# Attention stages of a graph network: one gathered column of every fourth group moves from ScalarE's single-row DMAs to GpSimd's indirect DMAs

### Which function is being tuned?

```python
h = (x @ W.T).reshape(n, H, C)                      # H = 4, C = 16
a_src = jnp.einsum('nhc,hc->nh', h, a_s)
alpha = jax.nn.leaky_relu(a_src[src] + a_dst[dst] + a_edge, 0.2)
amax = jax.ops.segment_max(alpha, dst, num_segments=n)
ex = jnp.exp(alpha - amax[dst])
den = jax.ops.segment_sum(ex, dst, num_segments=n)
alpha = ex / den[dst]
out = jax.ops.segment_sum(alpha[:, :, None] * h[src], dst, num_segments=n)
```

### What was edited?

ScalarE's loads of indices and its single-row DMAs are gone from both attention edge stages, with their semaphore and VectorE's wait for it. GpSimd now gathers 21, 22, 22 and 22 columns in four groups: 31 more indirect DMAs in each layer. SyncE's column stays as it was.

```diff
@@ -286,14 +286,9 @@
     return q == 0
 
 
-def by_act(q):
-
-    return q == 2
-
-
 def tiles_of(q, last, whole):
 
-    return whole if last or not (alone(q) or whole == FEW and by_act(q)) else whole - 1
+    return whole if last or not alone(q) else whole - 1
 
 
 def tiles_before(q, i, last, whole):
@@ -1527,7 +1522,6 @@
     inputs_in = [sem(f"inputs_in{k}") for k in range(2)]
     gathered = m.gathered
     rows_in = sem("rows_in")
-    act_rows_in = sem("act_rows_in")
     used = [sem(f"used{k}") for k in range(2)]
     carries_ready = sem("carries_ready")
     laid_out = sem("laid_out")
@@ -1687,24 +1681,7 @@
                 act.wait_ge(inputs_in[k], 32 * (n + 1))
                 nc.scalar.activation(adst_s[:, :, 1:W], adst_in[k].rearrange("p g h -> p h g"), ACT.Copy).then_inc(laid_out, 1)
 
-            def load_act_idx(g):
-                act.dma_start(m.act_idx[:, :], row_v[bass.ds(g * G + FEW - 1, 1), :], allow_slow_non_contiguous=True).then_inc(m.act_idx_in, 16)
-
-            def numbers(lo, hi):
-                _, nodes = nc.values_load_multi_w_load_instructions(
-                    m.act_idx[0:1, lo:hi], engines=[mybir.EngineType.Activation], min_val=0, max_val=N - 1,
-                    skip_runtime_bounds_check_because="they are numbers of nodes")
-                return nodes
-
-            def fetch(lo, nodes):
-                for e, node in enumerate(nodes):
-                    act.dma_start(rows_g[2][lo + e:lo + e + 1, FEW - 1, :], m.att_table[bass.ds(node, 1), :]).then_inc(act_rows_in, 16)
-
-            def wait_act_idx(i):
-                act.wait_ge(m.act_idx_in, 16 * (i + 1 + layer * QUADS))
-                act.sem_inc(m.turn, 1)
-
-            def body(q, g, i, last=False, ahead=True):
+            def body(q, g, i, last=False):
                 k, n = q % 2, 2 * i + q // 2
                 act.wait_ge(scores_ready, g + 1)
                 act.wait_ge(scanned, g + 1)
@@ -1712,11 +1689,6 @@
                 nc.scalar.activation(by_head(factors), along(args[:, 0, :, :], 2, HC), ACT.Exp).then_inc(exps_ready, 1)
                 if not last:
                     lay_out(1 - k, g + 1, n + k)
-                busy = not last and (q < 2 or ahead and q == 3)
-                if busy:
-                    lo, mid, hi = ((64, 80, 96), (96, 128, 128), None, (32, 48, 64))[q]
-                    nodes = numbers(lo, hi)
-                    fetch(lo, nodes[0:mid - lo])
                 act.wait_ge(scanned, g + 2)
                 act.wait_ge(stored[k], 16 * (n + 1))
                 nc.scalar.activation(rows_out[k][:, :, ACC:ROW], maxima[k][:, :, 1:W].rearrange("p h g -> p g h"), ACT.Copy)
@@ -1724,28 +1696,9 @@
                                      ACT.Copy).then_inc(rows_ready, 1)
                 act.wait_ge(rows_ready, g + 1)
                 act.dma_start(out_v[:, bass.ds(g * G, G), :], rows_out[k]).then_inc(stored[k], 16)
-                if last:
-                    return
-                if busy:
-                    fetch(mid, nodes[mid - lo:hi - lo])
-                if q == 2 and ahead:
-                    wait_act_idx(i + 1)
-                    fetch(0, numbers(0, 32))
-                if q == 1 and ahead:
-                    load_act_idx(4 * i + 6)
-
             act.wait_ge(carries_ready, 1)
-            load_act_idx(2)
             lay_out(0, 0, 0)
-            wait_act_idx(0)
-            for lo in (0, 32):
-                fetch(lo, numbers(lo, lo + 32))
-            with act.Fori(0, QUADS - 1) as i:
-                for q in range(AHEAD):
-                    body(q, 4 * i + q, i)
-            for q in range(AHEAD):
-                body(q, 4 * (QUADS - 1) + q, QUADS - 1, ahead=False)
-            body(0, 4 * QUADS, QUADS, last=True)
+            run_quads(act, body)
             act.wait_ge(stored[0], 16 * (PAIRS + 2))
             act.wait_ge(stored[1], 16 * (PAIRS + 1))
 
@@ -1808,8 +1761,6 @@
                 dve.wait_ge(gathered[q], 16 * (tiles_before(q, i, last, FEW) + tiles_earlier(q, layer)))
                 if alone(q) and not last:
                     dve.wait_ge(rows_in, 16 * P * (i + 1))
-                if by_act(q) and not last:
-                    dve.wait_ge(act_rows_in, 16 * P * (i + 1))
                 by_edge = rows_g[q][:, 0:FEW, ACC:ROW].rearrange("p g h -> p h g")
                 by_pick = rows_g[q][:, FEW:G, 0:ACC].rearrange("p g (h c) -> p h g c", h=H)[:, :, :, C]
                 nc.vector.tensor_tensor(raw[:, :, 0:FEW], by_edge, edge_term[:, :, 0:FEW], ALU.add)
```

### What did one profiled run look like?

One profiled execution on the slowest core, in us unless ns is written; L12 is line 12 of the kernel. 1 busy time (PEld: TensorE's weight loads), 2 busy tenths in 40 slices (PEclk: granted clock), 3 DMA queues, 4 the chain that ended last, 5 costly groups with the idle time before them and its releaser, 6 DMA issues. The chain is left out here.

```text
span 11359.7 us, 211620 instructions
## 1 busy us (share of the span) xinstructions
PE 10297.5 (91%) x55427; PEld 5624.9 (50%) x55427; DVE 7879.1 (69%) x8347; ACT 2589.0 (23%) x2745; POOL 8304.7 (73%) x8728
## 2 busy tenths in 40 slices
PE   5999999989999579999999999936999999999993
PEld 3666666656665434444444444423444444444441
DVE  6766667764443258878878878834887887887884
ACT  2222222212222122222222222211222222222220
POOL 6777777767777667777777777757777777777775
PEclk9999999989999579999999999967999999999996
DMA  5333333323333122222222222211222222222222
GB/s 136 85 85 82 84 83 84 84 70 88 88 91 84 52 56 66 70 70 68 68 70 70 67 70 70 66 46 42 70 67 69 70 69 67 69 70 67 70 66 68
DMA packets 544250, 827.85 MB, mean 73 GB/s; under 512 B 342395, under 2 KB 347102, under 8 KB 533980
## 3 DMA queue, kind: packets, MB, share of 16 engines
q0 software_dynamic: 279008, 302.99, 15.8%
q10 hardware_dynamic: 84780, 342.13, 7.8%
q1 hardware_dynamic: 179568, 175.19, 6.9%
HBM read 462.56 MB, written 361.81 MB: 73 GB/s over the span
## 5 line engine op out<-in xcount | busy, mean ns | idle before, releaser
L1645 POOL DMA_INDIRECT stream<-att_table,idx x4030 | 3809.4, 945 | 1229.3 <-issue 1229.0
L866 POOL DMA_INDIRECT work<-relu_table,idx x2844 | 2691.0, 946 | 964.5 <-issue 865.1
L1645 POOL DMA_INDIRECT work<-att_table,idx x1346 | 1272.8, 946 | 453.5 <-issue 410.0
L909 PE MATMUL psum<-h_nodes,x_nodes 128*128 128x448 bf16 x6750 | 1431.7, 369 | 114.5 <-DVE x_nodes L1144 112.3
L1663 PE MATMUL psum<-h_nodes,dst_hi 128*128 128x476 bf16 x6000 | 1266.6, 365 | 36.5 <-DVE dst_hi L1775 36.5
L1663 PE MATMUL psum<-h_nodes,dst_lo 128*128 128x476 bf16 x6000 | 1264.0, 365 | 0.0
L1663 PE MATMUL psum<-h_nodes,one_hot 128*128 128x476 bf16 x6000 | 1258.5, 364 | 0.0
L909 PEld LDWEIGHTS psum<-h_nodes,x_nodes 128*128 128x128 bf16 x6750 | 685.4, 102 | 853.6 <-issue 332.6
L1144 DVE TENSOR_TENSOR x_nodes<-psum,pick_mask 128x448 f32<-128x448 f32 x250 | 155.7, 623 | 1292.5 <-PE psum L909 1292.3
L1836 DVE TENSOR_TENSOR_SCAN work<-work,psum 128x1768 f32<-128x1768 f32 x250 | 959.1, 3836 | 23.1 <-issue 0.5
L1663 PE MATMUL psum<-one_hot,dst_lo 128*128 128x476 bf16 x4500 | 954.6, 364 | 0.0
(11 more groups left out here) (290 smaller groups left out, 12324.7 us busy)
## 6 DMA issues: line engine op xcount, KB each, us to landing
edge_rows<-work ACTq DMA_DIRECT2D x250, 900.0 KB
stream<-att_table ACTq DMA_DIRECT2D x7936, 0.3 KB
work<-att_table SPq DMA_DIRECT2D x7936, 0.3 KB
stream<-in_edge_attr SPq DMA_DIRECT2D x125, 800.0 KB
edge_sums<-work ACTq DMA_DIRECT2D x125, 800.0 KB
stream<-att_table,idx POOLq DMA_INDIRECT x4030
work<-relu_table SPq DMA_DIRECT2D x3968, 0.2 KB
work<-relu_table,idx POOLq DMA_INDIRECT x2844
```

Of the source, the lines that this page charges most:

```text
L866: pool.indirect_dma_start(rows_g[q][:, t, :], None, m.relu_table, bass.IndirectOffsetOnAxis(m.idx[:, q, t:t + 1], 0)).then_inc(gathered[q] ...
L909: done = nc.tensor.matmul(ps_rows, hots[c][:, b, :], pieces[:, :, piece, :], start=b == 0 and piece == 0, stop=b == RUNS - 1 and piece == ...
L1645: pool.indirect_dma_start(rows_g[q][:, t, :], None, m.att_table, bass.IndirectOffsetOnAxis(m.idx[:, q, t:t + 1], 0)).then_inc(gathered[q], 16)
```

### How long did it take before?

| | |
|---|---|
| time, median of 3 (lowest to highest) | 11363.86 us (11362.4 to 11368.66) |
| the profiled execution: time, and span of its trace | 11361.51 us, 11359.7 us |
| busy share of the span: PE, DVE, ACT, POOL | 91%, 69%, 23%, 73% |
| single-row DMAs of ScalarE (`stream<-att_table`) | 7936 |
| single-row DMAs of SyncE (`work<-att_table`) | 7936 |
| mean granted TensorE clock | 0.945 |

### Faster or slower?

The edit cost 0.67% of the run time.

| | before | after |
|---|---|---|
| time, median (lowest to highest), 4 runs each | 11363.14 us (11362.4 to 11368.66) | 11440.75 us (11437.23 to 11441.59) |
| ratio to before, 95% interval | | 1.0067 (1.0049 to 1.0084) |
| span of the trace | 11359.7 us | 11435.4 us |

The forecast was 11440 us. The traces show that the gathers were priced rightly, and that the picture of the loop around them was partly wrong.

What follows compares the result with a forecast made beforehand. The prediction took GpSimd to bound both attention edge stages: 62 more gathers at 1.247 us add 77.3 us to 11363.9, giving 11441.2 us, with nothing back from ScalarE's removed DMAs. It predicted 11440 us, range 11424 to 11450 us.

Steps and rivals of the forecast that it cites:

- the price of a gather and the sum: GpSimd, both attention edge stages: 31 x 2 = 62 more gathers at 1.247 us each, +77.3 us, 11441.2 us in all.
- sparing ScalarE brings nothing at the end: Both edge stages: removing ScalarE's issuing of 7936 single-row DMAs makes its exponentials earlier but brings nothing.
- the end of a round is set by GpSimd's next gather: Edge-stage loop: GpSimd's next gather, not when ScalarE or VectorE is done, ends a round; 86 gathers take 107.3 us.
- the 5.65 us that VectorE waits for "gathered rows": Edge-stage loop: VectorE was said to wait for gathered rows, 5.65 us once in every four groups.
- second, 2.3 us behind: Edge-stage loop: TensorE passes a group in 26.26 us when not held up, 105.0 us for four, against GpSimd's 107.3.
- the credit: Gathers no longer sharing DMA engines with ScalarE's small packets: 1 or 2 ns off each of 5438, 5 to 10 us back.

### Why was the prediction right, and where its picture was wrong?

**The main cause.** An edge stage works off 125 groups of columns; GpSimd gathers most of a group's rows, and VectorE closes the group with a scan. The change gives GpSimd one more gather in every four groups, 62 in all. In both kernels GpSimd starts an indirect gather every 1.2504 us through both edge stages and is held up by no other engine for more than 0.3 us. Its last gather sets the end: the last scan starts 10.1 us after it in both stages of the kernel before, and 9.6 and 9.7 us after it in the changed one. So 62 x 1.25 = 77.5 us were added; measured were 77.6. With the extra gather alone, into unused memory and with ScalarE's fetches kept, the kernel took 11438.6 us beside 11359.8 before, 78.8 us more. With ScalarE's fetches alone taken away, and their column left unfetched, it took 11360.7 us, the same as before.

**Right: the price of a gather and the sum.** The prediction took 1.247 us from a steady stretch, for 77.3 us in all. Busy 0.945 and issue 0.305 give 1.250, which is nearer to the 1.2504 measured: the 385 gathers of its window of 480 us include those cut at its ends, and at 1.2504 us the window holds 383.9. (86 x 1.247 is 107.2, not the 107.3 written there.)

**Right: sparing ScalarE brings nothing at the end.** 7936 single-row DMAs went, 32 of them taking 13 us of ScalarE's queue, and the time of the kernel without them and with the old number of gathers did not move (ratio 1.0, 0.999 to 1.0009). The gain is hidden and not absent: with 84 gathers in four groups, where GpSimd no longer sets the end, the same removal brought 71.1 us (11339.0 to 11267.9).

**Wrong: "the end of a round is set by GpSimd's next gather".** The prediction took this from GpSimd's never waiting for a buffer or another engine. It holds for the end of the stage, not for most of its rounds before. GpSimd began 76.9 us ahead of the scans and was met by them only after some 106 of 125 groups; until then the rounds were paced by something else, at 26.56 us a group (3293.0 / 124, and the same between 4323.2 and 6872.6 us, 96 groups) against GpSimd's 86 x 1.2504 / 4 = 26.88. Never waiting does not make an engine the bound: with 84 gathers in four groups and no fetches of ScalarE, GpSimd waits for nobody either, and the last scan starts 40.1 us after its last gather. So that the step came out right is in part luck. How near the other bound lay, the kernel before with two gathers fewer in four groups shows: it gained only 20.8 us of 155. Its scans took 3277.9 us in the first stage instead of 3293.0, and 3286.7 in the second instead of 3294.1, so they could have been only 15 and 7 us slower, some 0.1 us a group, before a part of the new gathers had been hidden.

**Wrong: the 5.65 us that VectorE waits for "gathered rows".** The wait is for SyncE's single-row fetch. The timeline of the kernel before, one such wait, with SyncE's last rows for the same group:

```profile
5283.14 14.35 SPq L321 DMA_DIRECT2D work<-att_table  x32
...
5299.51 0.31 DVE L1815 TENSOR_TENSOR work<-work 128x88 f32<-128x88 f32 x1 [5.68 <-DMA work<-att_table]
```

GpSimd's last gather for that buffer, in the same kernel's timeline of GpSimd:

```profile
5268.70 0.94 POOL L1645 DMA_INDIRECT work<-att_table,idx  x1 [0.30 <-issue]
```

It was issued by 5269.6, 30 us before VectorE went on; SyncE issued its last row at 5297.5. The label says so by itself: an indirect gather is shown with `,idx`, a plain fetch without it. I read the number and not the label, and so took the wait as a sign that GpSimd led the round.

**Wrong by omission: TensorE as "second, 2.3 us behind" in four groups.** TensorE's 26.26 us a group was read rightly, and with 84 gathers and no ScalarE fetches the scans do come 26.26 us apart in mid-stage. But between the two bounds there was a third in the kernel before, ScalarE. In group 3 of four, its exponentials wait behind 32 single-row DMAs. From the kernel before, still in mid-stage:

```profile
5261.55 12.97 ACTq L1701 DMA_DIRECT2D stream<-att_table  x32
...
5274.62 0.26 ACT L1711 ACTIVATE psum<-work 128x100 f32<-128x100 f32 x1 [17.74 <-issue]
...
5276.51 3.24 DVE L1833 TENSOR_TENSOR psum<-stream,psum 128x1700 f32<-128x1700 f32 x1 [4.49 <-ACT work L1712]
```

VectorE's scores had been ready at 5267.2, and ScalarE came at 5274.6, its issuing done. VectorE lost 4.4 us there in each four groups (270.2 us in 62). After the change that wait is all but gone, 3.6 us in the whole kernel. The lateness is passed on to SyncE, whose program waits for L1833 before it issues the next 32 rows: here L1833 ends at 5279.75, the rows go out from 5283.14, and VectorE waits for them until 5299.51. With 84 gathers VectorE waits 171.4 us for SyncE's rows from 4130 to 7360 us where ScalarE fetches, and 67.5 us where it doesn't. How the 71.1 us divide between the two waits no run shows.

**Wrong, but small: the credit.** The prediction allowed 5 to 10 us back from gathers undisturbed by ScalarE's packets. Their spacing went from 1.2504 to 1.2501 us with those packets taken away alone: 1 to 2 us over both stages.

The Trainium skill (Perfetto Trace Analysis, Identifying the Most-Contended Engine) says that among VectorE, ScalarE and GpSimd occupancy names the bottleneck, and that matmul occupancy is no good measure of how close TensorE is to its roofline. The trace fits the second: in the changed kernel from 5200 to 6200 us matmuls are shown busy for 976.05 of 1000 us although GpSimd held the pace, 27.1 us a group instead of 26.2. It does not fit the first: VectorE was busy for 789.57 us and GpSimd for 756.46, yet GpSimd set the end, since the 0.305 us before each gather are not counted as busy. The measurement decides.

### What carries over to other kernels?

Where one engine never waits, count its instructions times their spacing, idle issue time included, over the whole stage. Then compare, by first and last start, when that engine and the last consumer end the stage. If its last instruction sets the end, an instruction more on it costs its full spacing, whatever the others are spared; if the consumer ends well behind it, as with 84 gathers here (40.1 us), the engine is not the bound although it never waits. The comparison is needed because mid-stage can mislead: a head start can let the consumers run at another pace for most of a stage and still lose at its end, and a waits table of mid-stage then shows another bound than the one that counts. The Trainium skill (Perfetto Trace Analysis, DMA Optimizations) advises to balance DMAs over the engines that can issue them where descriptor generation binds; here the trace agrees, since the column moved from ScalarE to GpSimd cost 77.6 us, but ScalarE's share was itself not free: it held back the loop by 71 us where GpSimd, with 84 gathers in four groups, left it room.

### What did the runs show of the hardware that was not expected?

An indirect gather of 128 rows keeps its pace beside 7936 single-row DMAs of ScalarE and as many of SyncE: 1.2504 us with ScalarE's, 1.2501 without, a median of 0.944 us busy in both.

The changed kernel's profile also showed less packet time in GpSimd's queue, 12.9% of the 16 DMA engines' span where it was 15.8%. Neither half of the change alone is the reason: the kernel with ScalarE's fetches taken away and the one with the extra gathers alone both stand at 15.8%. Neither the spacing nor the time followed it, and what it comes from stays open:

```profile
q0 software_dynamic: 280992, 305.28, 12.9%
```
